# Opening of the attention stage reordered on all engines, the branch on the guard's flag moved into it, first three cells multiplied batch by batch

### Which function is being tuned?

```python
def attention(x):                      # per batch: 256 tokens, 16 heads of 8
    Q, K, V = proj(Wq, bq), proj(Wk, bk), proj(Wv, bv)
    def wl_step(acc, wl):              # 16 channels
        cpm, iw = wl
        m = cos(phase_modulators)[...] # one factor per channel and head
        scores = einsum('bhqd,bhkd->bhqk', Q * m, K * m) * SCALE
        scores = scores * cos(KERR * scores * scores)
        attn = softmax(scores)
        return acc + einsum('bhqk,bhkd->bhqd', attn, V) * iw
    ...
    return combined @ Wo + bo
x = x + 0.5 * ffn(layernorm(x))        # three cycles of a 4-layer coupling net
x = x + attention(layernorm(x))
x = x + 0.5 * ffn(layernorm(x))
```

### What does the change do?

The orders of the opening on TensorE, ScalarE and VectorE are rewritten. What runs ahead of the branch ends, on TensorE, with the natural scores of batch 0; the rest (`tensor_rest`, `scalar_first`, `vector_rest`) is inside it, and the general side gets its own short ends. Maxima of batch 0 and parts 0 and 1 are made inside the feed-forward stage's last steps on VectorE. Batch 0's scores are copied half by ScalarE, half by VectorE; all other score copies are VectorE's. The quarters of batch 0 are given out in another order among the other orders of ScalarE. The products of cells 0, 1 and 2 are made batch by batch, and all of pair 1's maxima and the turns of them stand in cell 0. Most single warming products of the opening are gone. The guard adds its weighted squares on GpSimd and needs one product.

```diff
@@ Ffn.vector
+            if u == STEPS - CHUNKS - 1 and guard:
+                guard.factors(dve)
             if next_norm and u >= STEPS - CHUNKS:
+                if u == STEPS - 1:
+                    opening.keep_maxima(dve, 0)
+                    next_norm.normalise_vector(dve, 2)
+                    opening.split_parts(dve, 1)
                 dve.wait_ge(self.x_ready, k + 1)
                 next_norm.statistics(dve, k)
-                if k:
+                if k in (1, 2):
                     next_norm.normalise_vector(dve, k - 1)
-                if k == 1:
-                    guard.factors(dve)
+                if k == 2:
+                    opening.split_parts(dve, 0)
         if next_norm:
-            opening.split_parts(dve, 0)
             next_norm.normalise_vector(dve, CHUNKS - 1)
@@ Opening
-    PROJECTED = (0, 2, 4, 0)
-    SCORES = (6, 2, 4, 0)
-    VALUES = 6
+    PROJECTED = (0, 2, 4, 6)
+    SCORES = (0, 2, 0, 2)
+    VALUES = 2
...
     def scores(self, pe, b):
+        pe.wait_ge(self.peak_ready, b + 1)
         if b == 0:
             pe.wait_ge(self.rows_set, 1 + HPG)
-            pe.wait_ge(self.ffn.ft_ready, STEPS + CHUNKS)
-        pe.wait_ge(self.peak_ready, b + 1)
-        keep_warm(self.nc, self.s, self.psum[:, self.SCORES[b], :], 1)
+        elif b == 2:
+            pe.wait_ge(self.st_first, 1)
+            pe.wait_ge(self.st_kept, 1)
+        elif b == 3:
+            pe.wait_ge(self.kept_values, 1)
         turned_scores(self.nc, self.s, self.pair(self.SCORES[b]), 0, b).then_inc(self.scored, 1)
...
+    def tensor_rest(self, pe):
+        ffn = self.ffn
+        self.turn_maxima(pe, 0)
         ffn.turn(pe, STEPS + 2)
-        pe.wait_ge(ffn.tanh_ready, STEPS)
-        keep_warm(self.nc, self.s, self.psum[:, 4, :], 4)
-        self.natural_scores(pe, 0)
+        self.scores(pe, 0)
+        self.natural_scores(pe, 1)
         self.project(pe, 2)
-        ffn.turn(pe, STEPS + 3)
-        self.turn_maxima(pe, 0)
-        self.natural_scores(pe, 1)
-        self.scores(pe, 0)
-        self.project(pe, 3)
         self.turn_maxima(pe, 1)
         self.scores(pe, 1)
+        ffn.turn(pe, STEPS + 3)
         self.natural_scores(pe, 2)
+        self.project(pe, 3)
+        self.turn_maxima(pe, 2)
+        self.natural_scores(pe, 3)
+        self.scores(pe, 2)
         self.values(pe)
-        self.turn_maxima(pe, 2)
-        self.scores(pe, 2)
-        self.natural_scores(pe, 3)
         self.turn_maxima(pe, 3)
         self.scores(pe, 3)
-        pe.wait_ge(self.st_kept, BATCH)
...
+    def vector_rest(self, dve):
         self.keep_maxima(dve, 1)
+        self.keep_scores(dve, 0)
         self.split_parts(dve, 2)
-        self.keep_scores_dve(dve, 1)
+        self.keep_scores(dve, 1)
         self.keep_maxima(dve, 2)
         self.split_parts(dve, 3)
+        self.keep_maxima(dve, 3)
+        self.keep_scores(dve, 2)
         self.keep_values(dve)
-        self.keep_scores_dve(dve, 2)
-        self.keep_maxima(dve, 3)
-        self.keep_scores_dve(dve, 3)
+        self.keep_scores(dve, 3)
@@ plan
-AT_FIRST = (("natx", (0, 0, 1, 1)), ("peakx", (2, 2)), ...
+AT_FIRST = (("natx", (0, 0, 0, 0)), ("peakx", (0, 0)), ...
@@ Attention
+    ORDER = ((0, 1, 4, 5, 2, 3),) + (tuple(range(SLOTS)),) * 3
...
+    def scalar_first(self, act, scale):
+
+        opening = self.opening
+        opening.keep_turned(act, 0)
+        opening.put(act, 2)
+        opening.keep_first_scores(act)
+        act.wait_ge(opening.st_first, 1)
+        self.quarter(act, scale, 0, 0)
+        opening.high_parts(act, 2)
+        opening.keep_turned(act, 1)
+        for turn in (1, 4, 5):
+            self.quarter(act, scale, 0, turn)
+        opening.put(act, 3)
+        act.wait_ge(opening.st_kept, 1)
+        for turn in (2, 3):
+            self.quarter(act, scale, 0, turn)
+        opening.high_parts(act, 3)
+        opening.keep_turned(act, 2)
+        act.wait_ge(opening.st_kept, 2)
+        for turn in self.ORDER[1]:
+            self.quarter(act, scale, 1, turn)
+        act.wait_ge(opening.st_kept, 3)
+        for turn in self.ORDER[2]:
+            if turn == self.ORDER[2][1]:
+                opening.keep_turned(act, 3)
+            self.quarter(act, scale, 2, turn)
+        act.wait_ge(opening.st_kept, BATCH)
+        for turn in self.ORDER[3]:
+            self.quarter(act, scale, 3, turn)
...
+    def products_of_batch(self, pe, c, b):
+
+        jj, bank = c % HPP, self.PV + c // HPP
+        if b < BATCH - 1:
+            pe.wait_ge(self.quarter_done, b * SLOTS + max(self.ORDER[b].index(2 * c + n) for n in range(2)) + 1)
+        else:
+            pe.wait_ge(self.exp_done, 2 * c + 2)
+        for kc in range(2):
+            ins = self.nc.tensor.matmul(self.psum[STRIP * b:STRIP * (b + 1), bank, :], self.v_now[:, b, kc, jj, :],
+                                        self.ex[:, 2 * c:2 * c + 2, b, kc, :], start=(jj == 0 and kc == 0),
+                                        stop=(jj == 1 and kc == 1))
+        return ins
+
+    def tensor_first(self, pe):
+
+        def burst(kind, k, n):
+            self.burst(pe, kind, k, n, 2 * (n % 2), 0, True, False)
+
+
+        pe.wait_ge(self.opening.st_kept, 3)
+        burst("natx", (1, 0), 0)
+        pe.wait_ge(self.v_ready, 2)
+        for c in range(2):
+            for b in range(BATCH - 1):
+                self.products_of_batch(pe, c, b)
+        pe.wait_ge(self.opening.st_kept, BATCH)
+        burst("natx", (1, 1), 1)
+        self.products_of_batch(pe, 0, BATCH - 1).then_inc(self.cell_done, 1)
+        burst("natx", (1, 2), 2)
+        self.products_of_batch(pe, 1, BATCH - 1).then_inc(self.cell_done, 1)
+        burst("natx", (1, 3), 3)
+        for b in range(BATCH):
+            ins = self.products_of_batch(pe, 2, b)
+        ins.then_inc(self.cell_done, 1)
+        for k in range(2):
+            burst("peakx", k, 4 + k)
```

More of the change, by code:

```diff
@@ L112, in __init__ @@
         self.early_loaded, self.weights_set = sem("early_loaded"), sem("guard_weights_set")
-        self.squares_ready, self.sums_ready = sem("squares_ready"), sem("sums_ready")
+        self.squares_ready, self.sums_ready, self.squares_step = (sem("squares_ready"), sem("sums_ready"),
+                                                                  sem("squares_step"))
         self.tops_step, self.flag_ready = sem("tops_step"), sem("flag_ready")
@@ L118, in __init__ @@
         self.early, self.squared = s.scratch(5 * 2048, EARLY_COLS), s.scratch(5 * 2048 + EARLY_COLS, EARLY_COLS)
-        self.weights, self.tops = sb("guard_weights", [P, 2]), sb("guard_tops", [1, 4])
+        self.weights, self.tops = sb("guard_weights", [P, 1]), sb("guard_tops", [1, 4])
         self.cos = sb("guard_cos", [P, 6, 2])
@@ L124, in set_weights @@
     def set_weights(self, pool):
-        self.nc.gpsimd.memset(self.weights[:, 0:1], 2 * ROW_NORM2).then_inc(self.weights_set, 1)
-        self.nc.gpsimd.memset(self.weights[:, 1:2], 2.0 / P).then_inc(self.weights_set, 1)
+        self.nc.gpsimd.memset(self.weights[:], 2.0).then_inc(self.weights_set, 1)
     def squares(self, pool):
+        nc, n = self.nc, 2 * P
         pool.wait_ge(self.early_loaded, 16)
-        self.nc.gpsimd.tensor_tensor(self.squared, self.early, self.early, ALU.mult).then_inc(self.squares_ready, 1)
+        nc.gpsimd.tensor_tensor(self.squared, self.early, self.early, ALU.mult).then_inc(self.squares_step, 1)
+        pool.wait_ge(self.squares_step, 1)
+        nc.gpsimd.tensor_scalar(self.squared[:, 0:n], self.squared[:, 0:n], ROW_NORM2, 0.0, ALU.mult,
+                                ALU.add).then_inc(self.squares_step, 1)
+        nc.gpsimd.tensor_scalar(self.squared[:, n:2 * n], self.squared[:, n:2 * n], 1.0 / P, 0.0, ALU.mult,
+                                ALU.add).then_inc(self.squares_step, 1)
+        pool.wait_ge(self.squares_step, 3)
+        nc.gpsimd.tensor_tensor(self.early[:, 0:n], self.squared[:, 0:n], self.squared[:, n:2 * n], ALU.add
+                                ).then_inc(self.squares_ready, 1)
     def sums(self, pe):
-        pe.wait_ge(self.weights_set, 2)
+        pe.wait_ge(self.weights_set, 1)
         pe.wait_ge(self.squares_ready, 1)
-        self.nc.tensor.matmul(self.sums_at, self.weights[:, 0:1], self.squared[:, 0:2 * P], start=True, stop=False)
-        self.nc.tensor.matmul(self.sums_at, self.weights[:, 1:2], self.squared[:, 2 * P:4 * P], start=False,
-                              stop=True).then_inc(self.sums_ready, 1)
+        self.nc.tensor.matmul(self.sums_at, self.weights[:], self.early[:, 0:2 * P], start=True, stop=True
+                              ).then_inc(self.sums_ready, 1)
     def flag(self, dve):
@@ L384, in tensor @@
                 self.turn(pe, t + 1)
+            if t == STEPS and guard:
+                self.turn(pe, STEPS)
             if t == 5 and guard:
@@ L408, in context_act, with scalar @@
```

(121 more changed lines are left out.)

### Where does the old version spend its time?

One profiled execution on the slowest core, in us unless ns is written; L12 is line 12 of the kernel. 1 busy time (PEld: TensorE's weight loads), 2 busy tenths in 40 slices (PEclk: granted clock), 3 DMA queues, 4 the chain that ended last, 5 costly groups with the idle time before them and its releaser, 6 DMA issues. The chain is left out here.

```text
span 538.9 us, 8503 instructions; the slowest of 8 cores (531.7 to 538.9 us)
## 1 busy us (share of the span) xinstructions
PE 442.3 (82%) x3362; PEld 178.4 (33%) x3362; DVE 478.6 (89%) x650; ACT 473.4 (88%) x400; POOL 35.7 (7%) x93
## 2 busy tenths in 40 slices
PE   8998768986876698776777988879887888788997
PEld 6565523322322223222222332223222222124564
DVE  4676489899999999999999999999999999998555
ACT  3556678999998999999999999999999999995443
POOL 7333100000000000000000000000000000000311
PEclk9999579989999999999999998888888888888888
DMA  5000000000000000000000000000000000000001
GB/s 152 2 2 0 0 2 1 1 1 1 1 1 0 1 0 2 2 1 0 1 1 1 0 2 2 0 1 1 1 0 1 0 2 2 1 0 2 1 1 40
DMA packets 1913, 3.13 MB, mean 6 GB/s; under 512 B 208, under 2 KB 1488, under 8 KB 1872
## 3 DMA queue, kind: packets, MB, share of 16 engines
q1 hardware_dynamic: 1872, 2.57, 1.7%
HBM read 2.05 MB, written 0.52 MB: 5 GB/s over the span
## 5 line engine op out<-in xcount | busy, mean ns | idle before, releaser
L1089 ACT ACTIVATE ex<-st 128x2048 f32<-128x2048 f32 (+1 forms) x253 | 425.9, 1774 | 7.0 <-PE psum L1219 4.2
L1219 PE MATMUL psum<-ex,v_now 128*32 128x512 f32 x2032 | 265.1, 648 | 71.0 <-ACT ex L1089 62.0
L1219 PEld LDWEIGHTS psum<-ex,v_now 128*32 128x32 f32 x2032 | 60.4, 114 | 226.0 <-issue 125.4
L1329 DVE SCALAR_TENSOR_TENSOR frac<-frac,bits 128x2048 f32<-128x2048 f32 x21 | 48.1, 2289 | 0.4
L1336 DVE SCALAR_TENSOR_TENSOR ex<-ex,frac 128x2048 f32<-128x2048 f32 x21 | 48.0, 2287 | 0.3
L1325 DVE SCALAR_TENSOR_TENSOR ex<-frac 128x2048 f32<-128x2048 f32 x21 | 47.5, 2261 | 0.1
L1350 DVE STREAM_TRANSPOSE turned<-psum 128x512 f32<-128x512 f32 x64 | 44.8, 705 | 1.4 <-PE psum L1211 0.2
L714 PE MATMUL psum<-warm 128*128 128x512 f32 x92 | 33.4, 487 | 3.5 <-ACT shift L651 2.1
L1278 DVE TENSOR_REDUCE peak<-psum 128x4 f32<-128x1024 f32 x28 | 33.3, 1215 | 1.9 <-PE psum L722 1.9
L1292 DVE COPY st<-psum 128x1024 f32<-128x1024 f32 x28 | 33.1, 1217 | 0.0
L229 POOL TENSOR_SCALAR ln_minus_mean_c<-ln_moments_c 128x2 f32<-128x2 f32 x4 | 0.8, 192 | 437.1 <-DVE ln_moments_c L220 437.1
(11 more groups left out here) (171 smaller groups left out, 428.6 us busy)
## 6 DMA issues: line engine op xcount, KB each, us to landing
groups<-in_groups_dram SPq DMA_DIRECT2D x1, 656.0 KB, 7.3
x<-in_x_dram SPq DMA_DIRECT2D x4, 128.0 KB, 3.5
out_dram<-x SPq DMA_DIRECT2D x4, 128.0 KB, 1.9
params<-in_params_dram SPq DMA_DIRECT2D x1, 322.0 KB, 7.6
ex<-in_early_dram SPq DMA_DIRECT2D x1, 256.0 KB, 5.6
params<-in_params_dram SPq DMA_DIRECT2D x1, 128.5 KB, 2.5
params<-in_params_dram SPq DMA_DIRECT2D x1, 126.5 KB, 4.5
```

Source lines behind the costliest of these rows:

```text
L1089: ins = self.nc.scalar.activation(self.ex[:, slot, batches].rearrange("p b k q -> p (b k q)"), self.s.st[:, pair, c % HPP, batches].rearra ...
L1219: ins = self.nc.tensor.matmul(self.psum[STRIP * b:STRIP * (b + 1), bank, :], self.v_now[:, b, kc, h * HPP + jj, :], self.ex[:, slots[0]:sl ...
L1329: nc.vector.scalar_tensor_tensor(out=m, in0=m, scalar=QW, in1=power, op0=ALU.add, op1=ALU.mult).then_inc(self.pass_done, 1)
```

### How fast was the old version?

| | before |
|---|---|
| median of 3 runs | 537.58 us (535.39 to 538.01) |
| the profiled execution | 540.68 us |
| its span, slowest core | 538.9 us |
| spans of the eight cores | 531.7 to 538.9 us |
| ScalarE busy | 473.4 us (88%) |
| VectorE busy | 478.6 us (89%) |
| TensorE busy | 442.3 us (82%) |

### What was expected?

ScalarE was taken to set the pace from about 74 us on, with the change acting before that. Terms of 3 + 1.2 - 1, given as about 3.5 us won, led to 534.0 us, range 529.0 to 539.0.

### Faster or slower?

New time over old: 1.0048, so close to no change.

| | before | after |
|---|---|---|
| median of 6 runs | 537.53 us (535.39 to 538.01) | 539.70 us (539.44 to 539.89) |
| ratio, 95% interval | | 1.0048 (1.0033 to 1.0062) |
| span of the profiled execution, slowest core | 538.9 us | 537.7 us |
| spans of the eight cores | 531.7 to 538.9 us | 535.9 to 537.7 us |
| ScalarE busy | 473.4 us | 472.9 us |

The account below looks back on a forecast made before the run.

Parts of the forecast that it names:

- The first exponentials: Opening, ScalarE: they start some 3 us earlier, with maxima 0 taken inside the feed-forward tail and only one head's scores copied.
- the quarter exponentials: Opening, ScalarE: the 24 of them end near 67 us instead of 71.6, as most of 5 us of waits disappears.
- The first full-width exponential: ScalarE, waiting for slot 0: cell 0 is released near 71 us instead of 74.2, 3 us won.
- one batch of a cell: TensorE, products by batch: about half a whole cell's 3.64 or 1.92 us each, so six take 6 to 11 us.
- The following wait of 1.2 us: ScalarE, after the wait for the first full-width cell: this wait should go too, 1.2 us won.
- VectorE's later start: VectorE, behind cell 2's products: its first offloaded exponential ends some 4 us later, charged at 1 us.
- the 3 + 1.2 us forecast: ScalarE: 3 us from cell 0's earlier release and 1.2 us from the following wait going.
- The way to the slower side: TensorE at low clock through twelve single-batch products, VectorE over 8 us later, ScalarE waits at cell 6's slot: 541 us; slower 0.15.
- 3 + 1.2 - 1: Whole kernel: cell 0's earlier release plus the following wait, less VectorE's later start, given as about 3.5 us won.

### Why was the prediction wrong?

The main cause of the loss is the order of VectorE's work in the first three cells. The change puts all six pieces of work on pair 1's maxima (four maxima, two copies of turned maxima) ahead of the passes of VectorE's first exponential. VectorE idles 7.2 us between them (3.87 + 1.05 + 1.04 + 1.23), because TensorE delivers what they read one at a time among the products. Then five passes, 8.5 us together, run in one piece, and only behind them come the copies of pair 1's first two scores, at 86.13 us instead of 84.08. TensorE waits 6.60 us for the banks they free, cell 4 is late, and ScalarE waits 7.75 us for its slot. Putting this order alone into the kernel before made it 5.5 us slower (542.75 us, ratio 1.0121, 1.0094 to 1.0147). Taking it alone out of the changed kernel brought 2.2 us by the medians (537.45 for 539.70); the intervals of the two ratios overlap, but in the profiled executions all eight cores lie below the changed kernel's fastest.

Point by point:

- The first exponentials were to start some 3 us earlier, and the quarter exponentials to end near 67 us instead of 71.6. The first quarter started 5.6 us earlier (46.98 us for 52.55), and the quarters ended at 67.90. Right.
- The first full-width exponential was to start near 71 us instead of 74.2, a gain of 3 us. It started at 71.47, a gain of 2.7. Right in size, but partly by luck: one batch of a cell was estimated at half a cell's time, and six of them at 6 to 11 us. The six took 5.86 us in a row, below that range although the clock was 0.50 up to 65 us (0.75 from 65 to 70); the last batch, which comes alone, cost twice its estimate. Alone it took 1.90 us, as long as the whole cell (1.92), since all of it lies in one strip of TensorE; four batches in a row took 1.94, for different strips overlap even when they are issued batch by batch. The last batch of cells 0 and 1 does stand alone. With the cells multiplied whole the full-width exponentials started at 69.79.
- The following wait of 1.2 us was to go. It went.
- VectorE's later start was priced at 1 us. This is the step that failed: it prices the later start by VectorE's own result and leaves out the work behind it. The prediction saw that the turned maxima come behind cell 2's products, but it followed only VectorE's exponential, on to the cell that reads it, where there is slack; that ended 2.05 us later (90.68 for 88.63) and no row of TensorE shows a wait for it in the 14 us behind. It didn't ask what stands behind the passes in VectorE's order. The score copies do, and TensorE's order makes cell 4 wait for them. Where 1 us was charged, ScalarE waited 7.75 us. At the end of its eighth full-width exponential it was 4.1 us ahead of before (85.98 us for 90.04), about the 3 + 1.2 us forecast; at the start of the unbroken run behind the wait it was 4.2 us behind (102.88 for 98.70). So the term was worth about 8 us.
- The way to the slower side that the prediction named was ScalarE waiting for a cell's slot through VectorE's lateness, but it put this down to TensorE at the low clock through all products by batch, and gave 541 us for it. The measured 539.70 us lies near that, by another path. TensorE was back at a granted clock of 1.00 from 70 to 80 us. The low clock came after the wait had begun: TensorE idled 6.60 us from 80.8, had a clock of 0.50 from 85 to 90 us, and cell 4 took 3.64 us instead of 1.92. So the low clock followed the wait and lengthened it. An estimate of its share: from the third score product to the end of cell 4 the changed kernel took 5.92 us and the kernel before, at the high clock, 3.14, so about 2.8 of the 7.75 us. No run shows it directly, as the one with warming products in that wait left the clock low.
- The forecast added 3 + 1.2 - 1 up to about 3.5 us; the sum is 3.2. That changes nothing in the outcome.

The Trainium skill, "TensorE: Matmul & The Clock Gate", section "The mechanism" in Part 3, says that TensorE pulls weight loads ahead of matmuls in flight where the row groups don't conflict or the load goes to the background buffer, while the matmuls themselves stay in order. The trace agrees with the first part for strips of columns: eight of the sixteen weight loads of cell 2, issued batch by batch, come within 0.18 us of 73.72 us, and the cell takes 1.94 us. Which of the two conditions let the loads go ahead, no run here shows.

The rest of the change is worth having. With VectorE's order as before and the cells multiplied whole, but the new opening and the branch inside it kept, the kernel took 534.13 us (ratio 0.9950, 0.9931 to 0.9969). The products by batch thus cost about 3.3 us once the order is mended (537.45 against 534.13). While it isn't, multiplying the cells whole brought 1.1 us by the medians (539.70 against 538.61), which the ratios do not show (1.0048 and 1.0054, 1.0022 to 1.0085). Slowest-core times also carry the clock: two cores of the kernel at 534.13 us had spans of 525.9 and 532.3 us, the first with TensorE's granted clock at 1.00 from 80 to 85 us, the second at 0.50. Two more cores at 1.00 had 528.4 us, so an estimate for this stretch is 3.9 of the 6.4 us.

### What carries over to other kernels?

When work is moved forward in an engine's order, follow every item that now stands behind something longer, not only the item that was moved: here the short score copies, 2.4 us of work behind 8.5 us of passes, were what TensorE and then ScalarE waited for. Long passes without a reader nearby belong into the gaps of an engine that waits for pieces from elsewhere; gathering the pieces in front of the passes turns each gap into lost time. An earlier start at the head of a pipeline is worth nothing if a later fixed point, such as a slot's release, does not move with it: here the full-width exponentials started 2.7 us earlier, and the slot that then held them up came free 4.3 us later (93.33 us for 89.07).

### What did the runs show of the hardware?

- Products on one strip of TensorE's columns, alone, took as long as the same number of products on each of the four strips together (1.90 us for 4 matmul instructions, 1.92 for 16), and issuing four strips' products strip by strip cost nothing (1.94 us).
- An idle stretch of TensorE of 3.64 us, with twelve warming products (3.03 us) ahead of it, was still followed by products at the low clock (granted clock 0.52 from 90 to 95 us, and 3.64 us for a cell that takes 1.92 at the high one).
- The same program on eight cores had TensorE at either level in the same stretch (1.00 or 0.50 from 80 to 85 us): spans of 525.9, 528.4 and 528.4 us on the three cores at 1.00, of 530.8 and 532.3 us on the two at 0.53 and 0.50.
